# First layer of a two-layer pair-attention kernel: row-tiled scores, one weighing block, softmax sums spread by DMA, a new order of a row

**Profiler page.** How to read it: one execution, slowest core, us unless ns; L and a number is a source line. 1 busy time by engine, 2 the same in 40 slices (tenths; PEclk the granted TensorE clock), 3 DMA queues, 4 the chain that set the end, 5 groups by cost and what they waited for, 6 DMA issues and landing times.

```text
span 4802.9 us, 136268 instructions
## 1 busy us (share of the span) xinstructions
PE 4579.5 (95%) x40196; PEld 3592.0 (75%) x40196; DVE 3959.4 (82%) x12015; ACT 3806.7 (79%) x11656; POOL 2185.5 (46%) x1950
## 2 busy tenths in 40 slices
PE   4549999999999999999999989999999999999999
PEld 0007777777777777777777767888888888888887
DVE  6767888888888888888888878888888888888888
ACT  3437888888888888888888868888888888888887
POOL 3005555555555555555555543333333333333333
PEclk7869999999999999999999999999999999999999
DMA  8974555555555555555545533444444444444443
GB/s 331 336 273 128 134 137 138 135 133 132 135 138 136 136 132 133 135 139 135 136 131 133 137 98 101 105 106 106 106 106 106 106 106 106 106 106 107 107 105 92
DMA packets 492432, 648.94 MB, mean 135 GB/s; under 512 B 82672, under 2 KB 319600, under 8 KB 492400
## 3 DMA queue, kind: packets, MB, share of 16 engines
q1 hardware_dynamic: 492400, 648.55, 48.9%
HBM read 242.42 MB, written 70.25 MB: 65 GB/s over the span
## 4 chain that ended last, share of the span: by engine, by line
PE 92%; DMA 3%; SPq 2%; DVE 1%; issue 1%; ACT 1%; POOL 0%; POOLq 0%; DVEq 0%; ACTq 0%
PE ps L560 18%; PE ps L576 16%; PE ps L599 11%; PE ps L655 10%; PE ps L539 10%; PE ps L550 5%; PE ps L637 5%; PE ps L585 4%; PE ps L631 3%; PE ps L703 3%; PE ps L691 3%; DMA abuf<-in_ln_b_dram 1%; DMA p_sb<-in_ln_b_dram 1%; PE ps L507 1%; PE ps L665 1%
## 5 line engine op out<-in xcount | busy, mean ns | idle before, releaser
L743 ACT ACTIVATE p_sb<-ps,nmax 128x256 f32<-128x256 f32 x4096 | 1922.9, 481 | 496.7 <-DVE nmax L912 483.7
L912 DVE CUSTOM_DVE_ANT_0 ps<-ps,nbias 128x256 f32<-128x256 f32 x4096 | 1654.7, 448 | 343.9 <-PE ps L550 224.6
L560 PE MATMUL ps<-ident_sb,p_sb 128*128 128x128 f32 x8192 | 1230.5, 273 | 0.4 <-ACT p_sb L743 0.4
L749 ACT ACTIVATE pT_sb<-ps 128x512 f32<-128x512 f32 x1664 | 1003.2, 603 | 123.0 <-PE ps L560 118.8
L560 PEld LDWEIGHTS ps<-ident_sb,p_sb 128*128 128x128 f32 x8192 | 960.1, 141 | 21.7 <-ACT p_sb L743 1.0
L743 ACT ACTIVATION_READ_ACCUMULATOR p_sb<-ps,nmax 128x1 f32 x4096 | 856.9, 209 | 0.0
L576 PE MATMUL ps<-pT_sb,v_sb 128*64 128x256 f32 (+1 forms) x8192 | 829.1, 388 | 0.0
L945 DVE SCALAR_TENSOR_TENSOR qk_sb<-ps,qk_sb 128x512 f16<-128x512 f32 x768 | 528.7, 688 | 200.4 <-ACT qk_sb L767 195.5
L539 PE MATMUL ps<-stacked 128*128 128x256 f16 x4096 | 618.0, 274 | 4.5 <-DMA stacked<-qk_sb 2.8
L422 POOL TENSOR_TENSOR sqr<-x 128x512 f32<-128x512 f32 x128 | 133.3, 1041 | 1004.9 <-DVE x L977 1004.9
L912 DVE DVE_READ_ACCUMULATOR2_ANT nmax<- 128x1 f32 x4096 | 577.3, 141 | 0.0
(11 more groups left out here) (129 smaller groups left out, 8048.5 us busy)
## 6 DMA issues: line engine op xcount, KB each, us to landing
stacked<-qk_sb SPq DMA_DIRECT2D x3072, 64.0 KB, 2.0
stacked<-qk_sb SPq DMA_DIRECT2D x1024, 128.0 KB, 2.3
x_in<-in_x_dram SPq DMA_DIRECT2D x128, 256.0 KB, 3.1
w_in<-in_ln_w_dram SPq DMA_DIRECT2D x128, 256.0 KB, 3.4
b_in<-in_ln_b_dram SPq DMA_DIRECT2D x128, 256.0 KB, 3.6
x_dram<-x SPq DMA_DIRECT2D x128, 256.0 KB, 2.2
ya<-x_dram SPq DMA_DIRECT2D x128, 256.0 KB, 2.7
out_dram<-sq SPq DMA_DIRECT2D x128, 256.0 KB, 2.2
```

The costliest lines, as they stand in the source:

```text
L560: last = nc.tensor.transpose(psT[h % 2][:, u, t * P:(t + 1) * P], p_sb[:, h % 4, t, u * P:(u + 1) * P], ident_sb[:])
L743: nc.scalar.activation(p_sb[:, h % 4, t, :], psS[h % 2][:, t, :], ACT.Exp, bias=nmax[:, par, 2 * h + t:2 * h + t + 1], scale=-1.0, accum_o ...
L749: nc.scalar.activation(pT_sb[:, h], psT[h % 2], ACT.Copy).then_inc(S["pt"], 1)
L912: last = v.tensor_tensor_reduce(psS[h % 2][:, t, :], psS[h % 2][:, t, :], nbias[:, h, t, :], 1.0, BIG, ALU.add, ALU.min, nmax[:, par, 2 * ...
```

**Timings so far.**

- measured, median of 3: 4812.96 us (4810.52 to 4819.46)
- the profiled execution: 4804.68 us, its span 4802.9 us
- first layer, rows in steady state: about 720 to 2700 us of the span
- one row of the first layer: 9.73 us (119 rows from 807.56 to 1964.90 us)
- second layer: about 2900 us to the end
- busy share of the span: TensorE 95%, VectorE 82%, ScalarE 79%, GpSimd 46%
- granted TensorE clock: 1.00 in the steady stretches of both layers

**Reference program.**

```python
def _L0_conv_ref(pair_rep, ln_w, ln_b, wq, wk, wv, wb, wg_w, wg_b, wrep_w, wrep_b):
    x = (pair_rep - mu) * rsqrt(var + EPS) * ln_w + ln_b
    q, k, v = proj(wq), proj(wk), proj(wv)           # (1, 4, 64, 256, 256)
    g = sigmoid(proj(wg_w) + wg_b)
    bias = einsum('hc,bcij->bhij', wb, x)
    scores = einsum('bhcij,bhcik->bhijk', q, k) * 64 ** -0.5 + bias[:, :, None, :, :]
    a = softmax(scores, axis=-1)
    o = g * einsum('bhijk,bhcik->bhcij', a, v)
    return einsum('oc,bcij->boij', wrep_w, o_transposed) + wrep_b   # added to x
```

**Change tried.**

- Scores: a head's 64 rows of the query and key parts are used where they lie. The two heads of a 128-row tile are issued in turn, on the lower and the upper 64 rows of the array, three part products each into a PSUM bank of their own. The stacking DMAs go.
- Values are weighed in one block of a row instead of two.
- Sums: VectorE takes the reciprocals into a 32-wide tile and transposes it in 32 x 32 blocks; a DMA stores that in DRAM and two others load it broadcast over partitions. VectorE multiplies the weighed values by the gates, GpSimd then multiplies by the spread inverse sums (`normalise_outputs`, one operation of 128 x 512 f32 for each row). `rwide`, `turn_sums` and the second VectorE pass go.
- The four transposes of a row are spread over the row's work with one PSUM bank; the third copy stands ahead of the next row's exponentials on ScalarE, and the fourth copy moves to VectorE. Query projections are made a row earlier.
- GpSimd's order for pair p becomes: three steps of the normalisation, outputs of row 2p-4, the other three steps, sums of squares of pair p-3, outputs of row 2p-3, residual of pair p-1. SyncE's `load_pair` keeps its wait: pair p is loaded once the residual of pair p-2 is done.

The diff, cut; removed lines of the `row0` functions stand in the kernel above.

```diff
+        psS0 = [ps[:, b, :].rearrange("p (t k) -> p t k", t=JT) for b in range(4)]
+        psT0 = ps[:, 4, :].rearrange("p (t j) -> p t j", t=JT)
+        psJ0 = [ps[:, b, :].rearrange("p (t j) -> p t j", t=2) for b in (5, 6)]
...
+                sp.wait_ge(S0["turned"], r + 1)
+                wait(sp, r_loaded, r * (16 * HH0) - 16 * HH0)
+                sp.dma_start(sums_dram[par].rearrange("c (s j) -> s c j", j=SQ), rturned[:]).then_inc(r_stored, 16)
+            def spread_sums(r, par):
+                sp.wait_ge(r_stored, r * 16 + 16)
+                wait(sp, S0["og"], r)
+                for hh in range(HH0):
+                    sp.dma_start(rspread[hh * D0:(hh + 1) * D0],
+                                 sums_dram[par, 0:NH0 * JT].rearrange("(m g t) q -> g m (t q)", m=MT, g=HH0)[hh]
+                                 .partition_broadcast(D0)).then_inc(r_loaded, 16)
             def row0(b, k, prv, cur, nxt):
                 r = b * 4 + k
+                if cur:
+                    store_sums(r, k % 2)
                 if cur and k % 2 == 0 and not (isinstance(b, int) and b * 2 + k // 2 + 2 >= NP):
                     load_pair(b * 2 + k // 2 + 2, k // 2)
-                if nxt:
...
                 if prv and cur and k % 2 == 1 and not (isinstance(b, int) and b * 2 + k // 2 < 1):
                     store_pair(b * 2 + k // 2 - 1, (k // 2 + 1) % 2)
+                if cur:
+                    spread_sums(r, k % 2)
             sp.wait_ge(setup_done, SETUP_OPS)
...
+            def normalise_outputs(r):
+                pool.wait_ge(S0["gate"], r + 1)
+                pool.wait_ge(r_loaded, r * (16 * HH0) + 16 * HH0)
+                wait(pool, S0["out"], r)
+                nc.gpsimd.tensor_tensor(og_sb[:], gr_sb[:], rspread, ALU.mult).then_inc(S0["og"], 1)
...
-                norm_pair(0, par)
-                residual_pair(0, par)
-            with pool.Fori(1, NP // 2) as i:
+            def pair0(i, par, first, out, sums, rest):
+                p = i * 2 + par
+                if first:
+                    center_pair(i, par)
+                if out:
+                    normalise_outputs(p * 2 - 4)
+                if first:
+                    split_pair(i, par)
+                if sums:
+                    sum_pair(i - 2 + (par + 1) // 2, (par + 1) % 2)
+                if out:
+                    normalise_outputs(p * 2 - 3)
+                if rest:
+                    residual_pair(i - 1 + par, 1 - par)
+            pair0(0, 0, True, False, False, False)
+            pair0(0, 1, True, False, False, True)
+            pair0(1, 0, True, True, False, True)
+            pair0(1, 1, True, True, True, True)
+            with pool.Fori(2, NP // 2) as i:
                 for par in range(2):
-                    norm_pair(i, par)
-                    sum_pair(i - 1, par)
-                    residual_pair(i, par)
-            for par in range(2):
-                sum_pair(NP // 2 - 1, par)
+                    pair0(i, par, True, True, True, True)
+            pair0(NP // 2, 0, False, True, True, True)
+            pair0(NP // 2, 1, False, True, True, False)
...
-            def scores0(r, h, par, nth):
-                g = r * NH0 + h
-                if h == 0:
-                    pe.wait_ge(l0_stacked[par], nth * (16 * 4 * HH0))
-                wait(pe, S0["exp"], g * 2 - 2)
-                m, hh = h // HH0, h % HH0
+            def scores0(r, m, par):
+                wait(pe, S0["exp"], (r * NH0 - NH0 + m * HH0 + HH0) * 2)
                 for t in range(JT):
-                    for a in range(2):
-                        last = mm(psS[h % 2][:, t, :], stacked0[:, par, hh, 0, m, t * P:(t + 1) * P],
-                                  stacked0[:, par, hh, 1 + a, m, :], start=(a == 0), stop=(a == 1))
-                last.then_inc(S0["s"], 1)
+                    for n, (a, c) in enumerate(PARTS):
+                        for hh in range(HH0):
+                            rows = slice(hh * D0, (hh + 1) * D0)
+                            last = mm(psS0[m * HH0 + hh][:, t, :], qk_sb[rows, par, a, m, t * P:(t + 1) * P],
+                                      qk_sb[rows, par, 2 + c, m, :], start=(n == 0), stop=(n == 2))
+                last.then_inc(S0["s"], HH0)
...
+            def turn_probs0(r, h):
+                pe.wait_ge(S0["exp"], (r * NH0 + h) * 2 + 2)
+                if h == 0:
+                    wait(pe, S0["ptv"], r)
+                else:
+                    pe.wait_ge(S0["pt"], r * 3 + h)
+                for t in range(JT):
+                    for u in range(JT):
+                        last = nc.tensor.transpose(psT0[:, u, t * P:(t + 1) * P],
+                                                   p_sb[:, h, t, u * P:(u + 1) * P], ident_sb[:])
+                last.then_inc(S0["t"], 1)
+            def weigh_values0(r, par):
+                pe.wait_ge(S0["ptv"], r + 1)
+                pe.wait_ge(S0["ve"], r + 1)
+                wait(pe, S0["gate"], r)
+                for m in range(MT):
+                    for u in range(JT):
+                        for hh in range(HH0):
+                            h, lo = m * HH0 + hh, hh * D0
+                            last = mm(psO[lo:lo + D0, m, :], v_sb[:, par, u, h * D0:(h + 1) * D0],
+                                      pT_sb[:, par * NH0 + h, u, :],
+                                      start=(u == 0), stop=(u == JT - 1), skip_group_check=True)
+                last.then_inc(S0["av"], 1)
...
+                two_on = not (isinstance(r, int) and r + 2 >= H)
+                k2 = (k + 2) % 4
+                xr2 = [xparts[:, k2 // 2, a, (k2 % 2) * W:(k2 % 2 + 1) * W] for a in range(2)]
+                if nxt and not cur:
+                    pe.wait_ge(S0["ln"], 1)
+                    project(0, split0["q"], xr).then_inc(S0["q"], 1)
+                if cur:
+                    turn_probs0(r, 0)
+                if nxt:
+                    wait(pe, S0["ve"], r + 1)
+                    wait(pe, S0["fin"], r - 1)
+                    project(1, split0["k"], xr).then_inc(S0["k"], 1)
+                if cur:
+                    scores0(r, 1, k % 2)
+                    turn_probs0(r, 1)
+                if prv:
+                    weigh_values0(r - 1, (k - 1) % 2)
+                if nxt:
+                    pe.wait_ge(S0["qe"], r + 2)
+                    project(0, split0["g"], xr).then_inc(S0["g"], 1)
+                    pe.wait_ge(S0["ke"], r + 2)
+                    scores0(r + 1, 0, (k + 1) % 2)
+                    for t in range(JT):
+                        for n, (a, c) in enumerate(PARTS):
+                            last = mm(psJ0[1][:, t, :], xr[a][:, t * P:(t + 1) * P], split0["v"][:, c, :],
+                                      start=(n == 0), stop=(n == 2))
+                    last.then_inc(S0["v"], 1)
+                if cur:
+                    turn_probs0(r, 2)
+                if nxt and two_on:
+                    if k2 % 2 == 0:
+                        pe.wait_ge(S0["ln"], (b + (k == 2)) * 2 + k2 // 2 + 1)
+                    pe.wait_ge(S0["ge"], r + 2)
+                    project(0, split0["q"], xr2).then_inc(S0["q"], 1)
+                if cur:
+                    turn_probs0(r, 3)
+                if prv:
+                    if nxt:
+                        pe.wait_ge(S0["ve"], r + 2)
+                    else:
+                        pe.wait_ge(S0["fin"], r - 1)
+                    pe.wait_ge(S0["og"], r)
+                    for m in range(MT):
+                        last = mm(psJ0[1][:, 0, :], wrep_sb[:, m, :], og_sb[:, m, :],
+                                  start=(m == 0), stop=(m == MT - 1))
+                    last.then_inc(S0["out"], 1)
             each_row(pe, H, 4, row0)
...
+            def exponentials0(r, h, par):
+                act.wait_ge(S0["max"], r * NH0 + h + 1)
+                wait(act, S0["t"], r * NH0 + h - 3)
+                for t in range(JT):
+                    nc.scalar.activation(p_sb[:, h, t, :], psS0[h][:, t, :], ACT.Exp,
+                                         bias=nmax[:, par, 2 * h + t:2 * h + t + 1], scale=-1.0,
+                                         accum_out=rsum[:, par, 2 * h + t:2 * h + t + 1]).then_inc(S0["exp"], 1)
+            def copy_turned0(r, h, par):
+                act.wait_ge(S0["t"], r * NH0 + h + 1)
+                wait(act, S0["av"], r - 1)
+                nc.scalar.activation(pT_sb[:, par * NH0 + h], psT0, ACT.Copy).then_inc(S0["pt"], 1)
...
+                def high_queries(r, par):
+                    act.wait_ge(S0["q"], r + 1)
+                    wait(act, S0["s"], r * NH0 - NH0)
+                    nc.scalar.activation(qk_sb[:, par, 0], psJ0[0], ACT.Copy, scale=-SCALE0).then_inc(S0["qh"], 1)
+                if nxt and not cur:
+                    high_queries(0, 0)
+                if cur:
+                    copy_turned0(r, 0, k % 2)
+                if nxt:
```

(124 more changed lines are left out.)

35 lines of the change are left out of this document (14 added, 21 removed).

**Predicted.** GpSimd's loop with the loads was to bound the first layer at 9.35 to 9.45 us a row, above TensorE's 8.8; against 9.73 that saves 0.32 us x 256 rows, about 80 us, giving 4732 us, range 4600 to 4795.

**Outcome.** The edit cost 0.84% of the run time.

| | before | after |
|---|---|---|
| measured, median of 4 | 4813.59 us | 4856.6 us (4847.89 to 4857.92) |
| ratio | | 1.0084, 95% interval 1.0067 to 1.0102 |
| busy share of the span: TensorE, VectorE, ScalarE, GpSimd | 95, 82, 79, 46% | 94, 78, 75, 51% |
| instructions of TensorE between 1000 and 2000 us | 8227 | 8476 |
| one row of the first layer | 9.73 us | 9.90 us (101 rows in 1000 us) |

What follows compares the result with a forecast made beforehand.

Steps and rivals of the forecast that it cites:

- TensorE bounds the first layer before: First layer before the change: TensorE busy 1000 us of 1000, about 102.8 rows of 9.73 us, so it bounds that layer.
- TensorE's saving in products: First-layer row on TensorE: transposes of the sums go, 0.5 us; scores in 12 steps instead of 16 save about 0.5.
- New waits of TensorE: First-layer row on TensorE: 0.1 us for short waits, for the fourth copy on VectorE and the single bank of transposes.
- The loop of GpSimd and the loads: First layer, per pair: 14.3 us of GpSimd work plus 4.6 for loads awaiting the residual, 18.9 us, the new bound.
- The way to the other side: Scores: two heads' products do not overlap, costing 0.93 us a row less 0.5, ending near 4920 us; slower given 0.08.

**Why the prediction was wrong.**

The forecast was 4732 us, from 4600 to 4795, and the kernel took 4856.6. The main cause is on TensorE: its own row was put at 8.8 us and took 9.9, because waits and array changes at the joints of its new order, put at 0.1 us a row, took about 1.2. Step by step:

**TensorE bounds the first layer before: right.** It was busy for the whole of 1000 us.

**TensorE's saving in products: right in kind, somewhat large.** The transposes of the sums went (5.2% of a row of 9.73 us, so 0.5 as said), the weighing in one block gave 0.14 us that was not counted, and the 64-row products of two heads overlap: 12 of them take the time of 6 full ones. But the scores fell from 1.86 to 1.52 us, 0.34 where 0.5 was said, because both blocks of scores start with a change of the array's shape, which the forecast put at nothing.

**New waits of TensorE, put at 0.1 us a row: this is the step that failed, and the main cause of the outcome.** In a row of 9.74 us TensorE's other blocks took 0.99 us more than before and so spent the 1.04 us that were saved; every second row took 0.3 us more on top, and the mean row went from 9.73 to 9.90 us. The forecast had looked for short waits at two places, for the fourth copy on VectorE and for the single bank of transposes. TensorE's waits show none for the first, and the second costs about 0.2 us; the two largest costs were at places that it did not price, and these two are shown by runs:

- The key projection writes the bank that the output product has just filled, and must wait until VectorE has added that product to the residual. Before, the output product had a bank of its own: the query and key projections behind it wrote two others, and the next to use its bank, the transposes of the sums, came 4.6 us later (1507.76 to 1512.38 us). With four banks of scores instead of two, the changed kernel has two banks instead of three for all projections and the output product, and only one block of four transposes lies between that product and the key projection. They would take 0.44 us; the key projection started 0.76 us after their start in one row of each pair and 0.92 to 1.07 in the other. With the second block of scores put in that place, and nothing else changed from a kernel that took 4854.4 us, the kernel took 4750.06: 0.41 us a row. That is 104 us, more than the whole loss of 43 and most of the 125 by which the forecast missed.
- Each change between the full array and the 64-row shape costs about 0.11 us: the next block's weight load, not idle otherwise, is idle for 0.21 us. The scores bring four such changes a row. With the scores over the full depth in the same number of steps (which leaves out the separation of the two heads), in a kernel whose chain of waits held TensorE alone, the time fell from 4727.82 to 4634.52 us, 0.36 us a row. The Trainium skill, "TensorEngine Tiling (Array Packing)", section Key Properties, says that changing the tiling mode, not just the tile, drains TensorE; the 0.76 us blocks beside 0.66 here agree. The weighing in halves of 64 columns changes the shape as well, but did so before too, twice a row instead of once (its weight load is idle for 0.17 us going in and the next one for 0.39 coming out).

The rest was read from the trace and not taken apart by a run. With score banks for all four heads only one bank is left for what is transposed, where two were, so the fourth block of transposes waits for ScalarE's copy of the third (its weight load idle 0.31 us, the block 0.66 instead of 0.44). The output product takes 1.03 us instead of 0.87 in every row, also in the kernels in which it waits for nothing; why stays open. The same page of the Trainium skill, under Gotcha 1: PSUM Pressure, says that row tiling raises the pressure on PSUM since different row tiles write to different banks; the waits of the key projection and of the fourth transposes agree, though that each head has a bank of its own through the whole row is this kernel's choice.

**The loop of GpSimd and the loads, put at 18.9 us a pair as the new bound: a real limit, but not the one that set this time.** The wait was there as said: GpSimd idles 263 us in 1000 ahead of the centring, 5.2 us a pair where 4.6 was read from issue and landing. But TensorE waited for GpSimd only 3.8 us in 1000. Making the residual earlier brought the loads 1 us forward and left GpSimd's wait (258 us) and the time (4854.4 against 4856.6 us) as they were, with TensorE filling the chain. The loop showed only once TensorE was faster. With the scores over the full depth and nothing else changed, TensorE's quick rows took 9.38 us but the mean row 9.69 (4805.54 us): the loop took 19.1 us in a pair whose chain held nothing else, and pairs took 19.4 in the mean. So this term was close, and rather short. With the second block of scores moved as well as the residual, the mean row was 9.47 us, and sending the loads ahead of the store of the sums then took out the rest, 0.06 us a row or 15 us. The forecast took 8.8 us as TensorE's row and let the loop's 9.4 stand over it, when TensorE's row was 9.9.

**The way to the other side was named wrongly.** It was that the two heads' products do not overlap. They do; the kernel got slower through what stands between the blocks. In sum the outcome is TensorE's: 222 us lie between the changed kernel and the one with residual, scores and loads moved and one array shape (4856.6 to 4634.52; 216 when each is set against the kernel before beside it). About 15 of them are the loads', and its row of 9.04 us still holds the waits of the transposed tiles.

**What to carry to other kernels.**

When one engine is busy all the time, a new order of its blocks is costed by its joints, not only by its blocks: for each block, ask which bank it writes, who reads that bank last, and how much work lies between. A block that is shortened by row tiling pays at its entry and at its exit, here 0.22 us for a block of 0.65, so small blocks of a tiled shape should be put together. A second engine's long wait on a load is no proof that the load costs time; here 5.2 us a pair were free until TensorE got faster.

**What the runs showed of the hardware.**

A change of the array's shape between 64 x 128 and 128 x 128 cost 0.09 to 0.13 us at the next block, at a granted clock of 1.00: the four intervals with a change in them took 0.56, 0.76, 0.76 and 0.76 us with 64-row scores and 0.44, 0.65, 0.67 and 0.65 at full depth. Two products on the two 64-row halves overlapped without loss: 12 of them took 0.83 us, 6 full ones 0.82.

The addition on VectorE started 0.04 us after the output product that ended at 1513.29, but 0.27 us after the next one. The second belongs to the first row of a pair, in which VectorE has three more semaphores to look at after that of the product. The chain of waits of the changed kernel shows them one after another, though the records don't show which of them was long satisfied:

```profile
1522.01 1.04 PE ps L708 x4
1523.05 0.03 issue
1523.07 0.04 DVEq L1092
1523.11 0.05 issue
1523.16 0.04 DVEq L42
1523.21 0.05 issue
1523.25 0.02 DVEq L42
1523.28 0.04 issue
1523.32 0.44 DVE x L1095
```

From 1000 to 2000 us it is so in every pair: by the timeline the addition starts 0.04 us behind the product in one row and 0.28 to 0.33 in the other, and the key projection behind it starts 0.76 us after the transposes ahead of it in the one and 0.92 to 1.07 in the other. That is 0.11 us in the mean row, by estimate some 28 of the 43 us lost. The kernel before has the same delay (0.04 and 0.29 to 0.33 us), and TensorE does not wait for it there.

Behind the wait for the product, each of the three took 0.07 to 0.09 us of a chain that TensorE was waiting on. If they were satisfied early, they would be better put ahead of the one that comes last; no run here tried that.
